# Another order of each engine's operations within a step of a software-pipelined Perceiver layer

**Trace summary.** How to read it: one execution, slowest core, us unless ns; L and a number is a source line. 1 busy time by engine, 2 the same in 40 slices (tenths; PEclk the granted TensorE clock), 3 DMA queues, 4 the chain that set the end, 5 groups by cost and what they waited for, 6 DMA issues and landing times.

```text
span 606.2 us, 18243 instructions
## 1 busy us (share of the span) xinstructions
PE 540.4 (89%) x6249; PEld 470.4 (78%) x6250; DVE 404.2 (67%) x1345; ACT 351.0 (58%) x644; POOL 124.8 (21%) x211
## 2 busy tenths in 40 slices
PE   1898999999999999999999999999999786419995
PEld 1776888888898979898989898989897675418995
DVE  1476676868677777777776868686857555354673
ACT  1455755666666666676767675757584544404552
POOL 4011111120202020202121202020201124411543
PEclk9999999999999999999999999999999969657999
DMA  8921120202020202011110202049000001103330
GB/s 253 296 82 38 43 81 1 81 2 78 0 78 0 78 1 77 20 58 42 36 64 14 75 3 78 0 91 298 1 2 2 1 28 46 52 23 84 93 90 11
DMA packets 37785, 36.38 MB, mean 60 GB/s; under 512 B 2578, under 2 KB 33865, under 8 KB 37752
## 3 DMA queue, kind: packets, MB, share of 16 engines
q1 hardware_dynamic: 36000, 32.62, 18.6%
q0 software_dynamic: 1664, 3.30, 1.8%
q10 hardware_dynamic: 88, 0.03, 0.0%
HBM read 15.94 MB, written 20.52 MB: 60 GB/s over the span
## 4 chain that ended last, share of the span: by engine, by line
PE 72%; DVE 11%; issue 7%; ACT 5%; DMA 2%; POOL 1%; ACTq 1%; DVEq 0%; SPq 0%; POOLq 0%
PE bank L473 10%; PE bank L530 9%; PE bank L518 9%; PE bank L500 6%; PE bank L509 4%; PE bank L459 4%; PE bank L675 4%; PE bank L682 3%; PE bank L461 3%; PE bank L460 3%; PE bank L567 3%; PE bank L551 3%; PE bank L453 2%; PE bank L585 2%; DVE clipped L1007 2%
## 5 line engine op out<-in xcount | busy, mean ns | idle before, releaser
L799 ACT ACTIVATE probs<-clipped 128x512 f32<-128x512 f32 x64 | 40.3, 630 | 62.1 <-DVE clipped L1007 62.0
L473 PE MATMUL bank<-lat_t,attn_weights 128*128 128x128 f32 x512 | 72.0, 284 | 0.4 <-DVE lat_t L985 0.4
L530 PE MATMUL bank<-h_t,attn_weights 128*128 128x128 f32 x512 | 70.1, 282 | 1.9 <-DVE h_t L985 1.9
L530 PEld LDWEIGHTS bank<-h_t,attn_weights 128*128 128x128 f32 x512 | 64.3, 198 | 2.7 <-issue 2.3
L473 PEld LDWEIGHTS bank<-lat_t,attn_weights 128*128 128x128 f32 x512 | 62.0, 191 | 3.5 <-DVE lat_t L985 0.6
L998 DVE SCALAR_TENSOR_TENSOR qk_t<-bank,phi_exp 128x512 f32<-128x512 f32 x64 | 44.2, 690 | 28.1 <-ACT phi_exp L809 27.8
L1007 DVE TENSOR_SCALAR clipped<-bank 128x512 f32<-128x512 f32 x64 | 44.0, 687 | 19.9 <-PE bank L461 19.7
L805 ACT ACTIVATE neg_relu<-bank 128x512 f32<-128x512 f32 x64 | 38.2, 598 | 29.3 <-PE bank L530 29.2
L991 DVE TENSOR_TENSOR t_lo<-bank,t_hi 128x512 fp32r<-128x512 f32 x64 | 43.9, 687 | 14.5 <-ACT t_hi L774 13.2
L774 ACT ACTIVATE t_hi<-bank 128x512 fp32r<-128x512 f32 x64 | 38.2, 597 | 24.7 <-PE bank L473 24.7
L1309 POOL TENSOR_TENSOR rstd_in<-var_in,minus_half 128x3 f32<-128x3 f32 x16 | 13.8, 863 | 181.7 <-DVE var_in L924 181.7
(11 more groups left out here) (197 smaller groups left out, 1249.6 us busy)
## 6 DMA issues: line engine op xcount, KB each, us to landing
slots_dram<-empty_record SPq DMA_DIRECT2D x16, 1028.0 KB, 5.9
ctx_in<-in_ctx_dram SPq DMA_DIRECT2D x16, 128.0 KB, 2.2
e_w<-in_L_ffn_w_dram SPq DMA_DIRECT2D x1, 2048.0 KB, 19.5
attn_weights<-slots_dram SPq DMA_DIRECT2D x24, 64.5 KB
o_l<-slots_dram SPq DMA_DIRECT2D x24, 64.0 KB
state<-in_x_dram SPq DMA_DIRECT2D x1, 896.0 KB, 9.6
e_w<-in_L_xattn_Wq_dram SPq DMA_DIRECT2D x1, 512.0 KB, 6.4
e_w<-in_L_xattn_Wkv_dram SPq DMA_DIRECT2D x1, 512.0 KB, 7.9
```

Source lines behind the costliest of these rows:

```text
L473: last = mm(bank[:, m * P:(m + 1) * P], absorbed[:, 4 * k + m, :], lat_t[:], start=True, stop=True)
L530: last = mm(bank[:, m * P:(m + 1) * P], w[:, c * P:(c + 1) * P], h_t[:], start=True, stop=True)
L799: nc.scalar.activation(probs[:, b, c * 512:(c + 1) * 512], clipped[:, n % 2, :], ACT.Exp, scale=SCALE).then_inc(probs_ready, 1)
```

**Old kernel.**

| what | value |
|---|---|
| median of three runs | 609.28 us |
| profiled execution | 608.02 us, span 606.2 us |
| busy over the span: PE, DVE, ACT, POOL | 540.4 (89%), 404.2 (67%), 351.0 (58%), 124.8 (21%) us |
| PE busy in 0 to 30 us | 14.52 us |
| PE busy in 30 to 60 us | 26.60 us |
| PE busy in 120 to 240 us | 118.25 us |
| PE busy in 240 to 360 us | 118.34 us |
| PE busy in 460 to 520 us | 46.00 us |
| DMA share in 0 to 30 us | 0.95 |

**Computes.**

```python
x = x + xattn(_layernorm(x), ctx_1024, ...)   # 16 heads of 64: softmax(clip(q k^T / 8, -11, 11)) v, @ Wo + bo
x = x + attn(_layernorm(x), ...)              # q, k = elu((h @ w) @ proj) + 1; causal linear attention; GELU MLP
x = x + ffn(_layernorm(x), ...)               # expert e = argmax of the gate; relu(z @ w1[e] + b1[e]) @ w2[e] + b2[e]
```

**Patch.** Only the order of calls within `step` changes, on TensorE, ScalarE, VectorE and GpSimd; the operations and the banks are the same. On TensorE x_pv (the probabilities' products) comes first, f_up moves behind the first turn of o_x, and the first scores of the second sequence move ahead of x's output projection. On ScalarE exponentials move behind value copies. On VectorE in_stats moves from behind the first clip to ahead of x_t_low, in_normalise to behind the first clip, and x_finish behind f_finish, the third clip and r_normalise. The setup's copies are interleaved otherwise.

```diff
 # TensorE
             def step(xf, xb, lf, lb, f, gi, batch, scattered, prep=None):
-
+                on(xb, x_pv, 0)
+                on(lf, l_inputs)
                 on(lb, l_av, 0)
                 on(xf, x_latents)
                 on(f, f_inputs)
-                on(lf, l_inputs)
-                on(xb, x_pv, 0)
                 on(xf, x_context)
+                on(lf, l_qk, 0)
                 on(xf, x_t, 0)
...
-                on(f, f_up)
-                on(xb, x_pv, 3)
-
                 on(lb, turn, LB, o_l, 0)
-                on(xf, x_scores, 0, 0)
+                on(xf, x_values, 0, 0)
                 on(lb, turn, LB, o_l, 1)
-                on(xf, x_values, 0, 0)
                 on(lf, l_values, 0)
                 on(xb, turn, XB, o_x, 0)
+                on(f, f_up)
+                on(xf, x_values, 0, 1)
+                on(xf, x_scores, 0, 1)
                 on(lb, out_projection, LB, ot_l, wo_l)
-                on(xf, x_values, 0, 1)
                 on(xb, turn, XB, o_x, 1)
-                on(xf, x_scores, 0, 1)
                 on(f, f_down)
                 on(batch, rank)
                 on(lf, l_scores)
+                on(xf, x_scores, 1, 0)
                 on(xb, out_projection, XB, ot_x, wo_x)
-                on(xf, x_scores, 1, 0)
                 on(xf, x_values, 1, 0)
 # ScalarE
+                on(lf, l_exp, 2)
+                on(lf, l_exp, 3)
+                on(xf, x_values, 0, 0)
                 on(lb, l_turned, 0)
                 on(lb, l_turned, 1)
-                on(xf, x_exp, 0, 0)
-                on(xf, x_values, 0, 0)
                 on(lf, l_values, 0)
                 on(xb, x_turned, 0)
                 on(f, f_gelu)
+                on(xf, x_values, 0, 1)
+                on(xf, x_exp, 0, 0)
                 on(xb, x_turned, 1)
-                on(xf, x_values, 0, 1)
                 on(xf, x_exp, 0, 1)
-                on(xf, x_exp, 1, 0)
                 on(xf, x_values, 1, 0)
                 on(lf, l_values, 1)
+                on(xf, x_exp, 1, 0)
                 on(xf, x_values, 1, 1)
                 on(xf, x_exp, 1, 1)
 # VectorE
                 on(lb, divide_heads, LB, 2, o_l, of_l, 1e-6)
+                on(gi, in_stats)
                 on(xf, x_t_low, 0)
...
                 on(xf, x_clip, 0, 0)
                 if prep == 0:
                     local_projected("wk", 1)
-                on(xb, divide_heads, XB, 3, o_x, of_x)
-                on(gi, in_stats)
+                on(gi, in_normalise)
+                on(lf, l_phi, 3)
+                on(batch, route_choose)
+                on(xf, x_clip, 0, 1)
                 on(lb, l_finish)
-                on(xf, x_clip, 0, 1)
                 on(f, f_finish)
+                on(xf, x_clip, 1, 0)
                 on(lf, l_mask, 0)
+                on(f, r_normalise)
+                on(xb, x_finish)
+                on(lf, l_mask, 1)
+                on(f, r_turned)
+                on(xb, x_normalise)
                 on(lb, l_normalise)
-                on(xb, x_finish)
-                on(f, r_normalise)
-                on(xf, x_clip, 1, 0)
-                on(lf, l_mask, 1)
-                on(xb, x_normalise)
-                on(f, r_turned)
-                on(gi, in_normalise)
+                on(f, r_logits)
                 on(xf, x_clip, 1, 1)
-                on(f, r_logits)
                 on(batch, route_slots)
 # GpSimd
-                on(xb, add_bo)
+                on(gi, rstd_of_in)
                 on(xf, x_context_low)
                 on(lf, l_split)
-                on(gi, rstd_of_in)
-                on(lb, rstd_of_z)
+                on(xb, add_bo)
                 on(f, rstd_of_r)
                 on(lb, add_b2)
+                on(lb, rstd_of_z)
                 on(xb, rstd_of_x1)
```

More of the change, by code:

```diff
@@ L615, in step @@
                     turn_local("wq")
-                on(lf, l_qk, 0)
                 on(xb, x_pv, 1)
+                on(lf, l_qk, 1)
                 on(xf, x_t, 1)
@@ L620, in step @@
                     turn_local("wk")
-                on(lf, l_qk, 1)
                 on(lb, l_av, 1)
@@ L626, in step @@
                     project_local("wq", 1)
+                on(xb, x_pv, 2)
                 on(lf, l_qk, 2)
-                on(xb, x_pv, 2)
                 on(xf, x_t, 3)
@@ L632, in step @@
                     project_local("wk", 1)
+                on(xb, x_pv, 3)
+                on(xf, x_scores, 0, 0)
                 on(lf, l_qk, 3)
-                on(f, f_up)
-                on(xb, x_pv, 3)
                 on(lb, turn, LB, o_l, 0)
-                on(xf, x_scores, 0, 0)
+                on(xf, x_values, 0, 0)
                 on(lb, turn, LB, o_l, 1)
-                on(xf, x_values, 0, 0)
                 on(lf, l_values, 0)
                 on(xb, turn, XB, o_x, 0)
+                on(f, f_up)
+                on(xf, x_values, 0, 1)
+                on(xf, x_scores, 0, 1)
                 on(lb, out_projection, LB, ot_l, wo_l)
-                on(xf, x_values, 0, 1)
                 on(xb, turn, XB, o_x, 1)
-                on(xf, x_scores, 0, 1)
                 on(f, f_down)
@@ L823, in step @@
                 on(xf, x_context)
[L824 to L829, removed]
-                if prep == 0:
+                on(lf, l_exp, 0)
+                on(xf, x_t, 0)
+                if prep == 0:
+                    values_high("x", 0)
+                on(xf, x_t, 1)
+                if prep == 0:
+                    weights_turned("wq", 0, 1)
+                on(lf, l_exp, 1)
+                on(xf, x_t, 2)
+                if prep == 0:
+                    weights_turned("wk", 0, 1)
+                on(xf, x_t, 3)
+                if prep == 0:
+                    local_projected("wq", 0)
                     local_projected("wk", 0)
@@ L1145, in step @@
             def step(xf, xb, lf, lb, f, gi, batch, scattered, prep=None):
+                on(lf, affine_out, LF, "h", h_t, 4)
                 on(xf, affine_out, XF, "lat", lat_t, 0)
-                on(lf, affine_out, LF, "h", h_t, 4)
+                on(xb, divide_heads, XB, 0, o_x, of_x)
                 on(lb, divide_heads, LB, 0, o_l, of_l, 1e-6)
-                on(xb, divide_heads, XB, 0, o_x, of_x)
                 on(lb, divide_heads, LB, 2, o_l, of_l, 1e-6)
+                on(gi, in_stats)
                 on(xf, x_t_low, 0)
@@ L1153, in step @@
                     values_low("x", 0)
-                on(f, affine_out, F, "h", f_t, 6)
                 on(xb, divide_heads, XB, 1, o_x, of_x)
@@ L1159, in step @@
                     weights_turned("wq", 1, 1)
-                on(lf, l_phi, 1)
-                on(lb, divide_heads, LB, 1, o_l, of_l, 1e-6)
+                on(xb, divide_heads, XB, 2, o_x, of_x)
                 on(xf, x_t_low, 2)
@@ L1164, in step @@
                     weights_turned("wk", 1, 1)
+                on(lf, l_phi, 1)
+                on(lb, divide_heads, LB, 1, o_l, of_l, 1e-6)
                 on(lb, divide_heads, LB, 3, o_l, of_l, 1e-6)
-                on(lf, l_phi, 2)
-                on(xb, divide_heads, XB, 2, o_x, of_x)
                 on(xf, x_t_low, 3)
@@ L1172, in step @@
                     values_low("l", 1)
-                on(lf, l_phi, 3)
-                on(batch, route_choose)
+                on(lf, l_phi, 2)
+                on(xb, divide_heads, XB, 3, o_x, of_x)
+                on(f, affine_out, F, "h", f_t, 6)
                 on(xf, x_clip, 0, 0)
```

**Outcome.** Faster: a run takes 2.3% less time than it did.

The changed kernel takes 594.14 us (594.0 to 595.33), against 608.23 us of the kernel before in the same runs: ratio 0.9773, 95% interval 0.9747 to 0.9799. The profiled execution has a span of 593.6 us, 12.6 us less than before. The forecast was 612 us, 605 to 618.

What follows compares the result with a forecast made beforehand. TensorE was taken to bound the kernel between 100 and 466 us, short of work only for two short waits per step. The sum was 609.3 - 3 (loop) + 6 (step 0), about 612 us, range 605 to 618.

Steps and rivals of the forecast that it cites:

- The bound of the loop's gain: Loop, 100 to 466 us: the change can give back no more than TensorE's 25 listed waits, about 5 us.
- The mechanism in the loop: Each loop step: TensorE waits once for VectorE's clip of a score bank, once for ScalarE's value copy; most should go.
- The feared new wait: Loop: ScalarE does x_turned behind the GELU and table loads, TensorE's projection of x waits; leaves -3 us of about 5.
- Step 0: First step: in_stats ahead of x_t_low waits for the second context tile; x_t_low starts near 30.0 us, +6 us.
- the last steps: End of the pipeline: the last steps, like the expert phase, keep their chains, 0 us.
- The sentence on the other side: Step 0: second context tile lands before 24 us, so the loop's 5 us come in full, about 604 us.

**Why the prediction was wrong.**

The main cause of the outcome, 594.1 us instead of 608.2 us, is that TensorE lost 1.2 us at the end of every step to VectorE's queue, and the new orders took that away: the end of a step, from the last product for linear attention's values to the gate's product, fell from 2.89 to 1.73 us and a whole step of the loop from 29.38 to 28.16 us, 13.3 us over 11 steps. Behind x's output projection VectorE had 5.1 us of work in a row, with the clip in its middle that TensorE needed; now it is 3.8 us, and the third clip lies before it.

- **The bound of the loop's gain was wrong, and this is the step that failed.** The prediction took the waits that the profile listed for TensorE, 25 with 4.9 us in all, for the most that the loop could give back. The true loss was 13.3 us in 11 steps. A matmul's row is longer (0.40 us) than the distance to the next start (0.23 us), so a wait hides behind the row of the matmul before it: of 1.17 us lost per step, 0.38 us were listed. The start times would have shown it, and so would the waits of the weight loads for the same stretch: their three largest add up to 18.4 us. So would the chain that ended last, which put 11% of the whole span on VectorE and 5% on ScalarE. The Trainium skill, "Perfetto Trace Analysis", section "Identifying the Most-Contended Engine", says that matmul busy time doesn't tell how close TensorE is to its limit, and points to the busy time of weight loads. The traces agree: from 120 to 240 us the weight loads were busy 103.22 us before and 108.26 us after, 4.9% more, where the steps came 4.3% faster, while matmul busy time went from 118.25 to 119.89 us, 1.4% more. The reason given there, that pipelined instructions look smaller in the trace, is not what these traces show: rows of 0.40 us (512 columns) start 0.23 us apart, so they look larger.

- **The mechanism in the loop was named, but as two separate waits.** The forecast had the clip and the value copy right as what TensorE waits for. It did not see that both hang on one row of work, the copy by way of the exponential that waits for the same clip. With only x_finish moved behind the third clip (and r_turned ahead of x_normalise), both listed waits of its matmuls vanished and the end of the step fell from 2.89 to 1.80 us, yet the kernel took 618.9 us (ratio 1.014): TensorE then waited at the next step's start for the last clip, and that start grew from 2.37 to 3.78 us. With in_stats and in_normalise moved ahead as well, from step 1 on, the start took 2.99 us and the kernel 603.8 us (0.991). ScalarE's and GpSimd's new lists were not run by themselves; VectorE's move left 0.07 us at the end of the step for them and for TensorE's list.

- **The gain needs the queues of several engines to fit.** TensorE's new order with the others' old ones took 681.7 us (1.118), since TensorE then waited for divisions that stand late in VectorE's old list, and VectorE stood 3.33 us in most steps at an operation whose input came later than that of the next one. The Trainium skill, "PSUM — Partial Sum Buffer", section "Engine vs sequencer instructions", calls the queues of VectorE, ScalarE and GpSimd strictly first in, first out; that wait in front of a clip that was ready agrees. In the changed kernel, putting back only TensorE's old start of the step cost 0.68 us per step (603.9 us in all), all of it at the start, which took 2.95 us instead of 2.25, and putting back only the place of the second sequence's first scores 1.88 us per step (620.9 us). So no single move made the gain, and the prices of taking single moves back add up to more than the 1.22 us.

- **The feared new wait was a wrong guess.** The prediction took 2 us off for x_turned behind the GELU on ScalarE. Between 100 and 455 us the changed kernel has no listed wait of TensorE's matmuls or weight loads for ScalarE. No hidden one shows either: in the step whose rows were read, x's output projection starts 0.24 us behind the matmul ahead of it, no more than undisturbed matmuls are apart.

- **Step 0 was right, and its size nearly so.** The prediction had in_stats, moved ahead of x_t_low, make VectorE stand for the second context tile and x_t_low begin near 30.0 us, for +6 us. It stood 6.44 us, x_t_low began at 30.61 us, and with in_stats of step 0 (and in_normalise and the rstd that follow it) put back alone the kernel took 587.0 us (0.963) and reached step 4 in 7.4 us less. By the first x_t_low 5.8 us of that were lost (8.17 us behind lat_t instead of 2.36), by the first clip 7.4 (18.67 instead of 11.25). The rest falls where TensorE's granted clock was at half (0.50 between 32 and 36 us).

- **Steps 1 to 3 were left out, and the last steps put at 0.** With step 0 put back, lat_t, VectorE's first operation of a step, comes in step 4 85.19 us behind that of step 0, against 88.69 before the change: 3.5 us gained while the pipeline fills. From lat_t of step 15 to zr_t of the last pair, the end of the pipeline, it is 4.6 us less, where 0 had been forecast; the last pair's h_t, 55.80 us behind lat_t before and 51.05 us after, already has all of it. In the drain VectorE's edits alone, x_finish late with in_stats and in_normalise early, took 1.0 of the 4.6 us (100.51 instead of 101.51 us). Which waits the rest of both gains comes from was not followed up.

The sum is then +1.5 (start) + 7.4 (step 0) - 3.5 (filling) - 13.3 (loop) - 4.6 (draining) - 0.2 (experts) = -12.7 us, against -12.6 us of the spans. The +1.5 us ahead of step 0 lies before anything that was moved, and the medians, 14.1 us apart, agree with the sum without it. The sentence on the other side named 604 us, if the context tile came early; it came as late as forecast, and the time was 594 us all the same, through a gain in the loop that neither side had counted.

**What to carry to other kernels.**

On an engine with overlapping records, price a wait from start to start against the same instructions undisturbed, not from the idle time listed for its matmuls; here that was 1.17 us against 0.38 us per step. The waits of the weight loads, 1.4 us per step, were nearer. Where several engines work through fixed lists, look at the list of the engine that feeds the bottleneck for the longest row of work without a pause, and move out of it what another part of the step can take; one engine's list changed alone can lose (here up to 12%). And look at the first pass through a loop by itself: an operation moved ahead for the loop may wait there for a load that in the loop has long landed (7.4 us here).

**What the runs showed of the hardware.**

A short time with little for TensorE to do lowered its clock. In the kernel after, around step 0's wait (busy us of each engine, granted clock, DMA share, GB/s):

```profile
26.00:30.00 4.00, 0.70 (x7) 0.47 (x5) 0.68 (x3) 0.95 (x2) 0.00 (x0) 1.00 0.99 259
...
32.00:34.00 2.00, 1.66 (x8) 1.39 (x8) 1.63 (x3) 0.54 (x2) 1.02 (x1) 0.50 0.00 0
...
38.00:40.00 2.00, 2.00 (x21) 2.00 (x20) 0.67 (x2) 1.37 (x3) 0.00 (x0) 1.00 0.00 0
```

TensorE was busy 0.70 of 4 us at the full level (2.4 GHz), then it worked at half (1.2 GHz), and the full level was back by 38 us. The projection of one local weight, 16 matmuls, tells the price: 3.76 us, nearly all at half, and 1.95 us at full:

```profile
33.77 3.76 PE L406 MATMUL bank<-proj_diag,e_w 128*128 128x128 f32 x16 [0.34 <-DVE e_w L942]
...
38.43 1.95 PE L406 MATMUL bank<-proj_diag,e_w 128*128 128x128 f32 x16
```

Before the change, and in the changed kernel with step 0's in_stats put back, the granted clock was 1.00 through the whole of that stretch. The Trainium skill, "TensorE: Matmul & The Clock Gate", Part 1, gives 1.2 GHz for an idle TensorE and 2.4 GHz for a busy one; the rows show both levels, the lower one after the stretch with little work.

The clock also fell in the loop of one run, where waits are shorter. With x_finish alone moved on VectorE, every fifth step took 31.3 us instead of 29.7, and in such a step the granted clock was:

```profile
261.00:264.00 3.00, 1.96 (x46) 1.41 (x47) 2.61 (x9) 1.19 (x2) 0.16 (x1) 0.99 0.13 38
264.00:266.00 2.00, 2.00 (x21) 1.88 (x18) 1.83 (x9) 0.69 (x2) 0.00 (x0) 0.50 1.07 344
```

Two waits of half a microsecond stood just ahead of it (in front of l_av and of x_latents, the step's first products). The other steps had the same waits and kept the full level, so the waits alone don't decide it, and no run shows what does. By 268 us the level was back at 1.00.
